# A four-layer attention and feed-forward kernel: layer 2's mixing and layer 3's quantised feed-forward rearranged

## The diff under test

In layer 2's mixing, the experts' results are fetched through a ring of eight tiles (`Fetched`, which `mha` of layer 3 already uses) in place of two group buffers (`Results`); the second half's gate chain is cut into links that lie between the tile steps; the values' products alternate between two PSUM banks; the head variances of each pair of tiles are raised to the power -0.5 on GpSimd as soon as they are there, and VectorE adds the result to the residual. In both 16-head attentions the context lies once in SBUF, values are projected for 128 tokens (two sequences) by one matmul, and four evictions of a group put them in place; initial loads are split between two queues. Layer 3's weights are made ternary inside its attention's tile loop, a step a tile. Its feed-forward becomes one stage: tokens are normalised on ScalarE, quantised, and transposed by the group ahead of the tiles that use them, into a padded buffer; each tap of a tile is two matmuls, one a sequence, whose shifted operand is a 64-column slice of that buffer.

```diff
-def mha(kit, tag, experts=None, ahead=None):
+def mha(kit, tag, experts=None, ahead=None, ternary=None):
...
-        cT = [sb(f"cT{i}", [C, NB, 2, S]) for i in range(2)]
+        cT = [sb(f"cT{i}", [C, GROUP]) for i in range(2)]
...
-            def values(g, half):
-                if g == 0 and half == 0:
+            def values(g):
+                if g == 0:
                     act.wait_ge(v_blank, 3)
-                act.wait_ge(v_ps, 2 * g + half + 1)
-                if g >= V_RING and half == 0:
+                act.wait_ge(v_ps, g + 1)
+                if g >= V_RING:
                     act.wait_ge(o_ps, GT * (g - V_RING) + GT)
-                b = g % V_RING * NB + 4 * half
-                for a in range(2):
-                    ins = nc.scalar.activation(V2[a * S:(a + 1) * S, b:b + 4, :, a * DH:(a + 1) * DH],
-                                               p_j[a * S:(a + 1) * S, :].rearrange("p (b i c) -> p b i c", b=4, c=2 * DH)[:, :, :, a * DH:(a + 1) * DH], ACT.Copy)
+                slots = V2[:, g % V_RING * NB:(g % V_RING + 1) * NB].rearrange("p (t e) i c -> p t e i c", e=2)
+                for e in range(2):
+                    for a in range(2):
+                        ins = nc.scalar.activation(slots[a * S:(a + 1) * S, :, e, :, a * DH:(a + 1) * DH],
+                                                   p_j[e * S:(e + 1) * S, :].rearrange("p (t i c) -> p t i c", t=GT, c=2 * DH)[:, :, :, a * DH:(a + 1) * DH], ACT.Copy)
                 ins.then_inc(v_ready, 1)
...
+                if weights and n == WEIGH_AT + weights.SUMMED:
+                    weights.mean(v, p_o)
...
+                if weights and 0 <= n - WEIGH_AT < weights.STEPS:
+                    weights.ternarise(v, n - WEIGH_AT)
...
-            def values(g, half):
-                if half == 0:
-                    pe.wait_ge(kT_ready, g + 1)
-                else:
-                    pe.wait_ge(v_ready, 2 * g + 1)
-                for b in range(4):
-                    ins = nc.tensor.matmul(p_j[:, b * C:(b + 1) * C], cT[g % 2][:, half * 4 + b], W["Wv"][:, :], start=True, stop=True)
+                nc.tensor.matmul(p_j[:, :], W["Wk"][:, :], cT[g % 2][:, :], start=True, stop=True).then_inc(k_ps, 1)
+
+            def values(g):
+                if g == 0:
+                    pe.wait_ge(rest_in, 16 * 6)
+                pe.wait_ge(kT_ready, g + 1)
+                for t in range(GT):
+                    ins = nc.tensor.matmul(p_j[:, t * C:(t + 1) * C], cT[g % 2][:, t * P:(t + 1) * P], W["Wv"][:, :], start=True, stop=True)
                 ins.then_inc(v_ps, 1)
...
-        results = Results(kit, experts, sb, sem)
+        results = Fetched(kit, experts, sb, sem)
...
+        outs = lambda k: p_g if k % 2 else p_o
...
-            for g in range(2):
-                results.fetch(pool, g, g, lambda i, k: i >= k)
-            for g in range(2, NG):
-                results.fetch(pool, g, g % 2, lambda i, k: i >= k)
-
-            for last, (a, b) in enumerate(BATCHES):
-                pool.wait_ge(hr_ready, last + 1)
-                for k in range(a, min(b, NP - 1)):
-                    h = cen[:, k % RING]
-                    nc.gpsimd.tensor_tensor(h, h, hr[:, k].unsqueeze(2).to_broadcast([P, 2 * H, DH]), ALU.mult).then_inc(scaled, 1)
-                    pool.wait_ge(scaled, SCALE * k + 1)
-                    wide = h.rearrange("p (u h) c -> p u (h c)", u=2)
-                    nc.gpsimd.tensor_tensor(wide, wide, out_w[:, :].unsqueeze(1).to_broadcast([P, 2, C]), ALU.mult).then_inc(scaled, 1)
-                    pool.wait_ge(scaled, SCALE * k + 2)
-                    x = X[:, 2 * k:2 * k + 2, :]
-                    nc.gpsimd.tensor_tensor(x, x, wide, ALU.add).then_inc(y_added, 1)
+            nc.gpsimd.memset(half_powers[:, :], -0.5).then_inc(halves_set, 1)
+            for f in range(TILES):
+                results.fetch(pool, f)
+            pool.wait_ge(halves_set, 1)
+            for k in range(NP - 1):
+                h = cen[:, k % RING]
+                pool.wait_ge(root_ready, k + 1)
+                nc.gpsimd.tensor_tensor(hr[:, k % RING], hv[:, k % RING], half_powers[:, :], ALU.pow).then_inc(scaled, 1)
+                pool.wait_ge(scaled, SCALE * k + 1)
+                nc.gpsimd.tensor_tensor(h, h, hr[:, k % RING].unsqueeze(2).to_broadcast([P, 2 * H, DH]), ALU.mult).then_inc(scaled, 1)
+                pool.wait_ge(scaled, SCALE * k + 2)
+                wide = h.rearrange("p (u h) c -> p u (h c)", u=2)
+                nc.gpsimd.tensor_tensor(wide, wide, out_w[:, :].unsqueeze(1).to_broadcast([P, 2, C]), ALU.mult).then_inc(scaled, 1)
...
-            def roots(a, b):
-                act.wait_ge(hv_ready, b)
-                nc.scalar.activation(hv[:, a:b, :], hv[:, a:b, :], ACT.Sqrt, scale=1.0 / DH, bias=ln_eps[:, :]).then_inc(root_ready, 1)
+                nc.scalar.activation(sq[k % 2][:, :, :], cen[:, k % RING], ACT.Square, scale=DH ** -0.5).then_inc(sq_ready, 1)
+
+            def variances(k):
+                act.wait_ge(hv_ready, k + 1)
+                if k < NP - 1:
+                    nc.scalar.activation(hv[:, k % RING], hv[:, k % RING], ACT.Identity, bias=ln_eps[:, :]).then_inc(root_ready, 1)
+                else:
+                    nc.scalar.activation(hv[:, k % RING], hv[:, k % RING], ACT.Sqrt, bias=ln_eps[:, :]).then_inc(root_ready, 1)
...
-                    chain(0)
-            chain(1)
-            for n in range(-1, TILES + 4):
+                    forget_gates(0)
+                    soft_exponential(0)
+                    soft_logarithm(0)
+                    least(0)
+            forget_gates(1)
+            for n in range(-1, TILES + 5):
                 if n + 1 < TILES:
                     decays(n + 1)
+                if n == 0:
...
-                results.add(v, g, s, lambda i: i < NG)
+                for half in range(2):
+                    results.add(v, 2 * g + half)
+                v.wait_ge(results.added, 2 * g + 2)
...
+            def add_y(k):
+                v.wait_ge(scaled, SCALE * k + 3)
+                x = X[:, 2 * k:2 * k + 2, :]
+                tt(x, x, cen[:, k % RING].rearrange("p (u h) c -> p u (h c)", u=2), ALU.add).then_inc(y_added, 1)
...
+                if 0 <= n - 1 <= CHAIN:
+                    chain(1, n - 1)
...
+    def ternarise(self, v, n):
...
+        if n < 2:
+            ins = nc.vector.tensor_reduce(self.wsum[:, n:n + 1], both[n], AX.X, ALU.add, apply_absolute_value=True)
+        elif n == 2:
+            ins = nc.vector.tensor_copy(q.identb[:, :], self.kit.ident[:, :])
+        elif n == 3:
+            v.wait_ge(self.mean_ready, 1)
+            ins = nc.vector.reciprocal(self.wscale[:, :], q.wmean[:, :])
+        elif n in (4, 8):
+            m = 1 if n == 4 else 0
+            ins = ts(wq[:, :], both[m], self.wscale[:, m:m + 1], q.ROUND, ALU.mult, ALU.add)
+        elif n in (5, 9):
+            ins = ts(wq[:, :], wq[:, :], q.ROUND, None, ALU.subtract)
+        elif n in (6, 10):
+            ins = ts(wq[:, :], wq[:, :], -1.0, 1.0, ALU.max, ALU.min)
+        elif n == 7:
+            ins = nc.vector.tensor_copy(q.w2q[:, :, :].rearrange("p k c -> p (k c)"), wq[:, :])
+        elif n == 11:
+            ins = ts(wq[:, :], wq[:, :], q.wmean[:, 0:1], None, ALU.mult)
+        else:
+            ins = tt(q.w1t[:, n - 12, :], wq[:, :], self.taps[:, n - 12, :], ALU.mult)
...
+        q = Quantised(sb)
+        mha(kit, attn, experts, ternary=(ffn, q))
+        quantised_ffn(kit, ffn, q, out)
...
-        xs = [sb(f"xs{i}", [C, TAPS, P]) for i in range(2)]
+        stats, mv, var = sb("stats", [P, GT, 6]), sb("mv", [P, GT, 2]), sb("var", [P, GT])
+        rstd, shift = [sb(f"rstd{i}", [P, GT]) for i in range(2)], [sb(f"shift{i}", [P, GT]) for i in range(2)]
+        xn, xq = ([sb(f"{n}{i}", [P, GT, C]) for i in range(2)] for n in ("xn", "xq"))
+        xT = [sb(f"xT{i}", [C, GT * 2, S + TAPS - 1]) for i in range(2)]
...
-            def shift(j, s, after):
-                if after(j, 2):
-                    pool.wait_ge(h_ps, j - 1)
-                t3 = lambda t: t.rearrange("c (b s) -> c b s", s=S)
-                src = t3(xT[:, bass.ds(j * P, P)])
-                nc.gpsimd.tensor_copy(t3(xs[s][:, 1, :]), src)
-                nc.gpsimd.tensor_copy(t3(xs[s][:, 0, :])[:, :, 1:S], src[:, :, 0:S - 1])
-                nc.gpsimd.tensor_copy(t3(xs[s][:, 2, :])[:, :, 0:S - 1], src[:, :, 1:S]).then_inc(xs_ready, 1)
...
+            def root(g):
+                pool.wait_ge(var_ready, g + 1)
+                if g >= 2:
+                    pool.wait_ge(xn_ready, g - 1)
+                nc.gpsimd.tensor_tensor(rstd[g % 2][:, :], var[:, :], kit.minus_half[:, :], ALU.pow).then_inc(rstd_ready, 1)
+
+            for n in STEPS:
+                g = group_at(n, 10)
+                if g is not None:
+                    root(g)
...
+            def spread(g):
+                for j in range(GT):
```

(202 more changed lines are left out.)

436 lines of the change are left out of this document (153 added, 283 removed).

## What the kernel has to compute

```python
# layers 0 and 3, mixing
qh, kh, vh = split(q @ Wq + bq), split(k @ Wk + bk), split(v @ Wv + bv)
out = softmax(qh @ kh.T / sqrt(d)) @ vh            # 16 heads of 8 channels
out = merge(out) @ Wo + bo
# layer 2, mixing (8 heads of 16 channels)
cs = cumsum(log_sigmoid(fg)); log_D = where(mask, cs_q - cs_k, -inf) + ig
D = exp(log_D - max(log_D)); Cm = (q @ k.T / sqrt(dh)) * D
h = (Cm / (maximum(abs(Cm.sum(-1)), exp(-max_log_D)) + EPS)) @ v
hn = (h - mean(h)) / sqrt(var(h) + LN_EPS) * out_w
# layer 3, feed-forward
h = bit_linear(x, w1)             # act_quant: round(x * 127 / max|x|) per token; weight_quant: -1, 0, 1
h = silu(depthwise_conv1d(h, conv_w, conv_b))      # three taps along the sequence
y = bit_linear(h, w2)
```

## Where the time went without the edit

| | |
|---|---|
| time, median of 3 runs | 1583.66 us (1583.03 to 1585.53) |
| profiled execution: own time, span | 1585.6 us, 1583.8 us |
| TensorE matmul busy | 1194.6 us (75%) |
| TensorE weight load busy | 937.5 us (59%) |
| VectorE busy | 936.6 us (59%) |
| ScalarE busy | 722.0 us (46%) |
| GpSimd busy | 566.7 us (36%) |
| mean granted TensorE clock | 0.844 |

### One profiled run, no edit

One profiled execution on the slowest core, in us unless ns is written; L12 is line 12 of the kernel. 1 busy time (PEld: TensorE's weight loads), 2 busy tenths in 40 slices (PEclk: granted clock), 3 DMA queues, 4 the chain that ended last, 5 costly groups with the idle time before them and its releaser, 6 DMA issues. The chain is left out here.

```text
span 1583.8 us, 33683 instructions
## 1 busy us (share of the span) xinstructions
PE 1194.6 (75%) x10495; PEld 937.5 (59%) x10499; DVE 936.6 (59%) x2901; ACT 722.0 (46%) x1400; POOL 566.7 (36%) x694
## 2 busy tenths in 40 slices
PE   4999856999279738999245884549997799942898
PEld 2666555999246628999123553539996466621454
DVE  2655456666376585666654454565665777648555
ACT  2555442666144405665144453405663455523355
POOL 2122113444572105443663033105443655113221
PEclk9999956999689658999677887559998799975899
DMA  4332011222245102223563410102223333110000
GB/s 111 74 93 69 8 54 28 70 70 64 74 139 202 56 1 58 69 69 63 124 122 73 162 30 3 54 1 68 68 70 87 79 68 68 14 43 0 11 20 23
DMA packets 151280, 101.26 MB, mean 64 GB/s; under 512 B 77569, under 2 KB 138370, under 8 KB 150722
## 3 DMA queue, kind: packets, MB, share of 16 engines
q1 hardware_dynamic: 135842, 63.10, 15.8%
q0 software_dynamic: 13312, 27.29, 7.5%
q10 hardware_dynamic: 2016, 9.47, 1.7%
HBM read 72.27 MB, written 23.86 MB: 61 GB/s over the span
## 5 line engine op out<-in xcount | busy, mean ns | idle before, releaser
L1032 POOL DMA_INDIRECT L_ffn_e_xin<-normed_rows,L_ffn_row_token x224 | 211.7, 945 | 362.4 <-PE L_ffn_e_p_x L1100 187.4
L1094 PE MATMUL L_ffn_e_p_h<-L_ffn_e_xT,L_ffn_e_w 128*128 128x128 f32 x1792 | 242.3, 280 | 0.0
L1069 DVE TENSOR_TENSOR L_ffn_e_hT<-L_ffn_e_p_h,L_ffn_w_b 128x512 f32<-128x512 f32 x224 | 155.0, 692 | 143.3 <-PE L_ffn_e_p_h L1094 142.9
L1106 PE MATMUL L_ffn_e_p_y<-L_ffn_w_w,L_ffn_e_hT 128*128 x1792 | 236.2, 275 | 0.0
L1094 PEld LDWEIGHTS L_ffn_e_p_h<-L_ffn_e_xT,L_ffn_e_w 128*128 128x128 f32 x1792 | 224.0, 196 | 0.0
L1106 PEld LDWEIGHTS L_ffn_e_p_y<-L_ffn_w_w,L_ffn_e_hT 128*128 128x128 f32 x1792 | 217.5, 192 | 0.1
L1056 ACT ACTIVATE L_ffn_e_hT<-L_ffn_e_hT 128x512 f32<-128x512 f32 x224 | 141.2, 631 | 164.1 <-DVE L_ffn_e_hT L1069 159.9
L1052 ACT ACTIVATE L_ffn_e_w<-L_ffn_w_w 128x512 f32 x224 | 137.4, 617 | 117.1 <-PEq L86 107.8
L1154 POOL DMA_INDIRECT L_xattn_rows<-expert_rows,L_xattn_where x128 | 125.8, 983 | 79.7 <-DVE L_xattn_where L1125 43.4
L395 DVE TENSOR_REDUCE L_xattn_mx<-L_xattn_p_s 128x16 f32<-128x1024 f32 x64 | 78.4, 1224 | 117.4 <-PE L_xattn_p_s L484 117.1
L2165 PE MATMUL L_ffn_m_p_h<-L_ffn_w1t,L_ffn_m_xs 128*128 128x512 f32 x192 | 89.4, 602 | 9.8 <-POOL L_ffn_m_xs L2095 9.7
(11 more groups left out here) (319 smaller groups left out, 2169.9 us busy)
## 6 DMA issues: line engine op xcount, KB each, us to landing
expert_rows<-L_ffn_e_y SPq DMA_DIRECT2D x224, 64.0 KB, 1.5
L_xattn_cT<-in_ctxT_dram SPq DMA_DIRECT2D x48, 256.0 KB, 3.5
normed_rows<-L_ffn_r_xn SPq DMA_DIRECT2D x24, 256.0 KB
L_ffn_w_w<-in_L_ffn_w_dram ACTq DMA_DIRECT2D x8, 768.0 KB, 5.1
L_ffn_w_w<-in_L_ffn_w_dram SPq DMA_DIRECT2D x2, 2304.0 KB, 11.0
L_xattn_Km<-L_xattn_KT SPq DMA_DIRECT2D x256, 16.0 KB
L_ffn_w_w<-in_L_ffn_w_dram SPq DMA_DIRECT2D x8, 512.0 KB, 5.2
L_xattn_c<-in_ctx_dram SPq DMA_DIRECT2D x16, 256.0 KB
```

Source lines behind the costliest of these rows:

```text
L1032: nc.gpsimd.indirect_dma_start(out=xin[:, i % D, :], out_offset=None, in_=kit.normed[:, :], in_offset=bass.IndirectOffsetOnAxis(ap=r.row_t ...
L1069: nc.vector.tensor_tensor(hT[s][:, :, :], p_h[s % 2][:, :].rearrange("p (k t) -> p k t", t=P), kit.B1[:, bass.ds(expert[u + 2], 1), :].squ ...
L1094: ins = nc.tensor.matmul(p_h[s % 2][:, k * P:(k + 1) * P], w1[s][:, k * P:(k + 1) * P], xT[:, s, :], start=True, stop=True)
L1106: ins = nc.tensor.matmul(p_y[s % 2][:, 0:C], hT[(s + 2) % D][:, k, :], kit.W2[:, bass.ds(expert[u], 1), k, :].squeeze(1), start=(k == 0), ...
```

## Expected

TensorE was to stay the limit in layer 3's feed-forward, with no engine full in layer 2's mixing. Feed-forward -40, mixing -26 and attentions -13 summed to -79 us, giving 1504 us, range 1470 to 1540 us.

## On the chip

Change in run time: -4.6%.

The changed kernel takes 1509.57 us (median of 4 runs, 1507.53 to 1515.12) against 1583.74 us: a ratio of 0.9536, 95% interval 0.9509 to 0.9562. Its profiled span is 1505.6 us against 1583.8 us, 78.2 us less; the medians lie 74.2 us apart. The mean granted clock is 0.86 against 0.844.

What follows compares the result with a forecast made beforehand.

Steps and rivals of the forecast that it cites:

- Layer 3's feed-forward: Layer 3's feed-forward: quantising laid into the products' stage, -45 us, plus 5 us for transposes, so -40 us.
- The opening: Layer 3's feed-forward: of the 55 us of quantising some 10 us remain to prepare the first group, so -45 us.
- two 64-column halves run side by side: Layer 3's feed-forward taps: halves overlap, twelve 128x64 matmuls near 2.8 us; if not, 2.74 us more a tile, +88 us.
- the eight groups' transposes: Layer 3's feed-forward: transposes added to TensorE's work in the products, about 5 us at full clock.
- Layer 2's mixing: Layer 2's mixing: no engine full in gates or loop; table loads, chain and fetches save, GpSimd's power costs: -26 us.
- Fetching the experts' results through a ring: Layer 2's mixing: earlier fetches save perhaps 15 us.
- The second half's gate chain: Layer 2's mixing: the second half's chain goes under the loop, -8 us.
- eight table loads: Layer 2's mixing: eight table loads of 1.28 us go, -10 us.
- The power on 128x16: Layer 2's mixing, GpSimd: could take 5.5 us, with two multiplications near 6.9 us a pair against about 6.4: +5 us.
- The two 16-head attentions: Both 16-head attentions: one projection round trip a group dropped, less 6 us for the weights' steps: -13 us.
- Projecting the values once: Both 16-head attentions: one projection round trip a group dropped, about 1.2 us, sixteen times.
- The ternary weights' steps: 16-head attentions: the weights' steps cost 6 us, taken off the gain from the dropped projection round trips.

## Review

### Why the total was close, and which steps were not

The forecast was 1504 us and 1509.57 us was measured. The main cause was named: quantising layer 3's tokens, 55 us of its own in which TensorE was busy for 9.13 us, now runs under the products. With everything else as changed but all tokens quantised ahead of the tiles, the kernel took 1553.48 us, 44 us more, and 40.5 of that lies in this last stretch. Layer 2's mixing is the second cause, worth 32.7 us in the two traces. Term by term:

- **Layer 3's feed-forward, forecast -40, measured -36.6 us.** The opening gave 48.3 us where 45 was expected. That two 64-column halves run side by side was right: twelve matmuls of them take 2.79 us, six of 128 columns 2.74. What was left out is what it costs to go from one shape to the other: the tile's step grew from 3.24 to 3.49 us. With one 128-column matmul a tap, which reads the second sequence two places off and so only serves to time the shape, it was 3.24 us again, 7.8 us less over the 32 tiles. The rest of the loop's 11.7 us is the eight groups' transposes, which were counted: the loop is 3.8 us shorter where they are done ahead. The Trainium skill, on the page TensorEngine Tiling (Array Packing), section Tiling Modes, says that changing the tiling mode, and not just the tile, drains the TensorE; the trace agrees, with 0.25 us for a change there and back.
- **Layer 2's mixing, forecast -26, measured -32.7 us, from other terms than named.**
  - Fetching the experts' results through a ring was to save 15 us; from the first to the last group's root the gates take 73.3 us where they took 75.8, so 2.5 (70.4 to 74.8 in the other runs with these gates). In both kernels GpSimd issues 64 fetches, one every 1.25 us, with one long stop in which it waits for VectorE; what shrank is chiefly that stop, from 7.30 to 4.94 us.
  - The second half's gate chain, laid under the loop, was to save 8 us and saved 7.0 (from the last group's root to the first weighted tile).
  - Replacing ScalarE's five batches of square roots by a power on GpSimd had been given 10 us for eight table loads less 5 for the power. Six loads went (34 before and 28 after in the whole program), 7.7 us. The power on 128x16 was feared at 5.5 us and took 2.90. With the two multiplications GpSimd has 4.25 us of work a pair of tiles in a loop of 4.75 us a pair (6.1 before, where the forecast said 6.4): in the even part it is busy for 35.70 of 40 us and still waits 0.13 to 0.56 us for ScalarE before each power, so it doesn't hold the loop but comes near. With the five batches put back the stage took 14.6 us more, 10.3 of it in the loop.
  - One term was missing: before, TensorE waited 6.4 us for the third group's forget rows, because their transfer stood behind the second half's store and all expert weights. With that order put back the kernel took 1533.14 us, 24 us more; this is more than the order cost before, as the store now also waits for the chain's links in the loop. What the two PSUM banks give is not isolated by any run.
- **The table loads.** Before, a batch of roots costs ScalarE two loads of 1.28 us, one to the root's table and one back to the exponential's. The Trainium skill, on the page ScalarE: Activation LUTs, section What ACT_TABLE_LOAD costs, gives about 1283 ns for one; the trace agrees. The same section adds a drain of about 1380 ns to each switch; here 1.66 us lie between the starts of the two loads, with the root itself inside, so no such drain shows. In the loop of before the granted clock was 0.66 in the 10 us behind a batch, after TensorE had been busy for only 2.71 of 5 us, and 1.00 in the next 10; at its lowest it was 0.50, the lower of the clock's two levels (1.2 and 2.4 GHz). With the batches put back alone it stayed at 1.00 behind one batch and was 0.66 over 5 us behind the next, 0.96 over the loop's last 41 us. So a clock halved behind each batch belongs to the loop of before, and why it fell there and mostly not in the experiment is open.
- **The two 16-head attentions, forecast -13, measured -10.7 and +4.3 us.** The step that failed is the size and place of the gain.
  - Projecting the values once saves 0.71 us a group (four tile steps take 19.55 us in place of 20.26), not 1.2, and the loops as a whole gained little or nothing: from the second to the last tile 145.1 us in place of 146.5 in the first attention, 147.0 in place of 146.6 in layer 3's. In the new order TensorE waits up to 1.3 us for ScalarE once a group, where it waited 0.5 at most. Behind some of these waits the granted clock falls to its lower level (0.50 from 75 to 78 us), and that group takes about 21.1 us. The kernel before has no such fall in either loop, the changed kernel has one in each, and other runs with these loops have up to three.
  - The first attention won 9.1 of its 10.7 us before its first product with the values, which the forecast had not priced. Of that, 6.0 us lie ahead of the first scores (23.90 in place of 29.87 us): the transfers of the first keys stood behind seven loads of the residual in the queue and now go as soon as the keys are there. This is read from the traces; no run puts the old order of the loads back, and the other 3.1 us are not isolated.
  - Layer 3's attention lost its gain in the opening: a 3.47 us memset had moved in front of the first tile's maximum. Put back, the opening fell from 33.6 to 29.0 us, and the whole attention from 193.6 to 189.7 us (189.3 before). The ternary weights' steps in the loop were given 6 us; no run isolates them. From the second tile on this attention takes 1.9 us longer than the first one, which has none, and in the other runs between 1.7 us less and 4.1 us more.

The range of 1470 to 1540 us held the result, and that the total came so close is in part luck, as the errors have both signs: +3.4 us on the feed-forward, -6.7 on layer 2, +6.6 on the attentions, and -2.5 us between these stages, which is less than the scatter of their starts.

### What to carry to other kernels

A stage in which no engine is full is a chain (quantising ahead of the tiles took 52 us, with no engine busy for more than 27), and the cheapest place for it is under a loop that one engine fills; price it by what it adds to that engine. When serial work moves into a loop, look at the transfers that wait for its result: their place in the queue decides whether the loop waits. A memset of 3.47 us cost nothing in one place of VectorE's program and 4.6 us in another, depending on what stood behind it.

### What the runs showed of the hardware

GpSimd's power of 128x4 took 1.02 to 1.38 us and that of 128x16 2.90 us, so four times the elements cost two to three times the time, not four. Alternating between 128x128 matmuls and pairs of 128x64 costs 0.25 us a tile beside the matmuls themselves, although the pairs overlap (2.79 us for twelve halves, 2.74 for six whole ones). In the attention's loop a wait of 1.3 us on TensorE, once a group, was followed in some groups by the lower clock level, which made the group 1.5 us longer.
